# Graph attention kernel: q through bf16 one-hot products, adjacency counted in steps of 250 edges by 10 nodes

### What does this kernel compute?

```python
# attention, for each edge e (8 heads of 8 for q and k, 8 heads of 16 for v)
q = (x @ Wq).reshape(n, H, DQ // H)
k = conv(x[src], edge_attr, edge_sh, ...)       # 64 wide
v = conv(x[src], edge_attr, edge_sh, ...)       # 128 wide
alpha = einsum('ehq,qk,ehk->eh', q[dst], Wdot, k)
attn = softmax of alpha over the edges of one dst
out = segment_sum(attn[..., None] * v, dst) @ Wout
# then, for each of 3 layers
agg = segment_sum(x[src], dst)
h = relu(relu((x + agg) @ W1 + b1) @ W2 + b2);  x = batch norm of h
```

### What does the change do?

q is no longer gathered by edge. It is split into three bf16 parts and kept as 25 blocks of 125 nodes; each of 224 steps (one chunk of 500 edges against one block) loads its block, builds a one-hot of 125 nodes by 500 edges, and 12 small products (4 groups of edges by 3 parts) give the q rows. alpha is made up over the steps, from a ring of 27 chunks of k; 24 steps run after the last slot. The adjacency steps are 250 edges by a window of 10 nodes: 712 of them, taken in 356 pairs, two pairs a slot in the first 156 slots and one pair in the other 44. The stores of the counts are issued by SyncE, not ScalarE.

```diff
-    SK = 4
-    WA = 20
+    JA = 2
+    GA = JA * P
+    NCA = E // GA
+    WA = 10
+    SA = NCA + NWA - 1
+    NPAIR = SA // 2
+    TWO = NPAIR - NC
+    RING = 27
+    QP = 3
...
+            def load_dl(i, q):
+                sp.dma_start(dl[:, q, :], one(dl_v, i)[0, q].partition_broadcast(128)).then_inc(s_dl[q], 16)
+
+            def load_q(s, k):
+                b = sp.value_load(walkB[0:1, 1, bass.ds(s, 1)], min_val=0, max_val=NB - 1)
+                sp.dma_start(q_now[:, k, :], q_table[bass.ds(b, 1)][0]).then_inc(s_q_now[k], 16)
...
+            def puts(m, k):
+                sp.wait_ge(s_narrowed, m + 3)
+                sp.sem_inc(s_pad, 1)
+                for t in range(2):
+                    put(2 * m + t, k, t)
...
+            def slot(i, q, pairs):
+                g = 2 * i + q
+                next_loads(i, q, g)
+                for m, k, seen in pairs:
+                    puts(m, k)
+                next_step(i, q, g)
+                store(i, q)
...
-            def gather_q(q, g):
-                pool.wait_ge(s_idx_q, g + 1)
-                pool.sem_inc(s_pad, 1)
-                for j in range(G):
-                    pool.indirect_dma_start(qg[:, q * G + j, :], None, q_table,
-                                            bass.IndirectOffsetOnAxis(ap=idx_slot[:, q, G + j:G + j + 1], axis=0)).then_inc(s_q_rows[q], 16)
...
-            def count(n, k, x_copied=0):
-                pe.wait_ge(s_marked, n + 1)
-                pe.wait_ge(s_taken, n + 1)
...
+            def count(m, k):
+                pe.wait_ge(s_marked, m + 1)
+                pe.wait_ge(s_taken, m + 2)
+                for t in range(2):
+                    for j in range(JA):
+                        mm = pe.matmul(bank[4][0:P, t * PW:(t + 1) * PW], lhsT=ohl[:, k, t, j, :], rhs=ohp[:, k, t, j, :],
+                                       start=(j == 0), stop=(j == JA - 1))
+                mm.then_inc(s_counted, 1)
+
+            def q_edges(i, k, s):
+                pe.wait_ge(s_ohT, done(s))
+                pe.wait_ge(s_q_now[k], 16 * i + 16)
                 for j in range(G):
+                    for t in range(QP):
+                        mm = pe.matmul(bank[0][0:P, j * DK:(j + 1) * DK], lhsT=ohT[:, k, j * P:(j + 1) * P],
+                                       rhs=q_now[0:P, k, t * DK:(t + 1) * DK], start=(t == 0), stop=(t == QP - 1))
+                mm.then_inc(s_q_edges, 1)
...
+                m, k, seen = pairs[0]
+                count(m, k)
+                if within(g + 2):
+                    pe.wait_ge(s_xTc, done(g + 2))
+                else:
+                    pe.wait_ge(s_qk, g)
+                q_edges(i, q, g)
+                for m, k, seen in pairs[1:]:
+                    count(m, k)
...
-                dve.wait_ge(s_q_rows[q], 16 * G * i + 16 * G)
-                dve.wait_ge(s_k, g + 1)
-                dve.tensor_tensor(kt[:, q, :, :], kt[:, q, :, :], qg[:, q * G:(q + 1) * G, :], ALU.mult).then_inc(s_qk, 1)
...
+            def one_hot(i, q, s):
+                dve.wait_ge(s_dl[q], 16 * i + 16)
+                dve.wait_ge(s_q_edges, two_ago(s))
+                dve.tensor_scalar(ohT[:, q, :], dl[0:P, q, :], iota_col[0:P, :], None, ALU.is_equal).then_inc(s_ohT, 1)
+
+            def alpha(s, keys_made=None):
+                c = dve.value_load(walkB[0:1, 0, bass.ds(s, 1)], min_val=0, max_val=NC - 1)
+                dve.wait_ge(s_q_edges, done(s))
+                dve.wait_ge(s_k, keys_made or 2 * s + 2)
+                dve.tensor_tensor(qk[:, :, :], kt[:, bass.ds(c % RING, 1), :, :].rearrange("p o j k -> p (o j) k"),
+                                  bank[0][0:P, 0:G * DK].rearrange("p (j k) -> p j k", j=G), ALU.mult).then_inc(s_qk, 1)
+                dve.wait_ge(s_qk, s + 1)
+                dve.reduce_sum(part_alpha[:, :], qk[:, :, :].rearrange("p j (h k) -> p (j h) k", h=H), axis=AX_X).then_inc(s_reduced, 1)
...
+                o = alpha_em[:, bass.ds(c * (G * H), G * H)]
+                dve.tensor_tensor(o, o, part_alpha[:, :], ALU.add).then_inc(s_alpha, 1)
...
+                dve.scalar_tensor_tensor(out=cnt[:, k, 0, :], in0=cnt[:, 1 - k, 1, :], scalar=keep[:, bass.ds(2 * m, 1)],
+                                         in1=bank[4][0:P, 0:PW], op0=ALU.mult, op1=ALU.add).then_inc(s_half, 1)
+                dve.wait_ge(s_half, m + 1)
+                dve.scalar_tensor_tensor(out=cnt[:, k, 1, :], in0=cnt[:, k, 0, :], scalar=keep[:, bass.ds(2 * m + 1, 1)],
+                                         in1=bank[4][0:P, PW:2 * PW], op0=ALU.mult, op1=ALU.add).then_inc(s_taken, 1)
...
+                for m, k, seen in pairs:
+                    mark(m, k)
                 if within(g + 3):
                     part3(1 - q, g + 3)
+                one_hot(i, q, g)
                 finish(i, q, g)
+                if before:
+                    drop(before)
+                take(*pairs[0][0:2])
+                alpha(g)
+                for m, k, seen in pairs[1:]:
+                    take(m, k)
```

More of the change, by code:

```diff
@@ L62, in gnn @@
     NG = [(g, min(4, NB - g)) for g in range(0, NB, 4)]
[L63 removed]
+    assert N == NB * P and E == IT * 2 * GE and SA == SK[0] * QA and TWO % 2 == 0 and E == CH * CE and GW * WA == 4 * P
     ctx = ExitStack()
@@ L197, in gnn @@
         turned = bank[1][0:TERMS * A, :].bitcast(BF16)[:, 0:2 * G * PW_T].rearrange("p (r e) -> p r e", r=2 * G)
[L199 to L205, removed]
+        srcR, dstR, hiA, dlA, okA = (bufA[0:QA, k * SK[0] * GA:(k + 1) * SK[0] * GA].rearrange("s (k e) -> s k e", k=SK[0]) for k in range(5))
+        dstRB = alpha_em[0:QB, 0:SK[1] * GE].rearrange("s (k e) -> s k e", k=SK[1])
+        startB = [alpha_em[0:QA, 2000:2000 + NCA], alpha_em[0:QB, 2000 + NCA:2000 + NCA + NC]]
+        junk = alpha_em[0:QA, 2600:2600 + NCA]
         deg0, deg1 = (alpha_em[0:100, 3000 + k * 1000:4000 + k * 1000] for k in range(2))
@@ L336, in store @@
             def store(i, q):
-                sp.wait_ge(s_values, 2 * i + q + 1)
+                sp.wait_ge(s_values, done(2 * i + q))
                 sp.sem_inc(s_pad, 1)
                 sp.dma_start(one(v_v, i)[0, q], vo_rows[:, q, :]).then_inc(s_values_st[q], 16)
[L341 to L346, removed]
             for q in range(2):
@@ L368, in _ @@
[L368 to L371, removed]
+            sp.wait_ge(s_dl_st, 16)
+            for q in range(2):
+                load_dl(0, q)
+            sp.wait_ge(s_qst, 16)
+            sp.wait_ge(s_goal, 1)
+            load_q(0, 0)
+            sp.wait_ge(s_flag, 1)
+            over_sp["reg"] = sp.value_load(flag_i[0:1, 0:1], min_val=0, max_val=1)
+            sp.wait_ge(s_cnt0, 1)
+            for k in range(2):
+                sp.dma_start(adj[:, NWA + 2 + k, :], cnt_bf_rows[:, k, 0, :]).then_inc(s_adj_st[k], 16)
+                sp.dma_start(adj_res[:, NWA + 2 + k, :], cnt_res_rows[:, k, 0, :]).then_inc(s_adj_res_st[k], 16)
@@ new lines, in next_loads, with next_step @@
+            def next_loads(i, q, g):
+                if within(g + 4):
+                    sp.wait_ge(s_idx[q], 16 * i + 32)
+                    sp.sem_inc(s_pad, 1)
+                    load_idx(i + 2, q)
+                    sp.wait_ge(s_rest1, g + 3)
+                    sp.sem_inc(s_pad, 1)
+                    load_es(i + 2, q)
+            def next_step(i, q, s):
+                sp.wait_ge(s_q_edges, one_ago(s))
+                sp.sem_inc(s_pad, 1)
+                load_q(s + 1, 1 - q)
+                sp.wait_ge(s_ohT, done(s))
+                sp.sem_inc(s_pad, 1)
+                load_dl(i + 1, q)
@@ new lines, in slot @@
+            def slot(i, q, pairs):
[5 more added lines that the diff above has]
+                store(i, q)
+            slot(0, 0, [])
+            slot(0, 1, two_pairs(0))
+            with sp.Fori(1, TWO // 2) as i:
+                for q in range(2):
+                    slot(i, q, two_pairs(2 * i + q - 1))
+            slot(TWO // 2, 0, two_pairs(TWO - 1))
+            slot(TWO // 2, 1, one_pair(TWO // 2, 0))
@@ new lines, in _ @@
+            with sp.Fori(TWO // 2 + 1, IT - 2) as i:
+                slot(i, 0, one_pair(i - 1, 1))
+                slot(i, 1, one_pair(i, 0))
+            for i in (IT - 2, IT - 1):
+                slot(i, 0, one_pair(i - 1, 1))
+                slot(i, 1, one_pair(i, 0))
+            for m, k, seen in one_pair(IT - 1, 1):
+                puts(m, k)
+            for k in range(2):
+                sp.wait_ge(s_adj_st[k], 16 * NPAIR + 16)
+                sp.wait_ge(s_adj_res_st[k], 16)
+            with sp.If(over_sp["reg"]):
+                for k in range(2):
+                    sp.wait_ge(s_adj_res_st[k], 16 * NPAIR + 16)
+                sp.sem_inc(s_pad, 1)
@@ L374, in _ @@
+            sp.sem_inc(s_afree, 1)
+            with sp.Fori(IT, SB // 2 - 1) as i:
+                for q in range(2):
+                    next_step(i, q, 2 * i + q)
+            sp.wait_ge(s_q_edges, one_ago(SB - 2))
```

(171 more changed lines are left out.)

274 lines of the change are left out of this document (144 added, 130 removed).

### Where does the old version spend its time?

How to read it: one execution, slowest core, us unless ns; L and a number is a source line. 1 busy time by engine, 2 the same in 40 slices (tenths; PEclk the granted TensorE clock), 3 DMA queues, 4 the chain that set the end, 5 groups by cost and what they waited for, 6 DMA issues and landing times.

```text
span 3630.9 us, 65303 instructions
## 1 busy us (share of the span) xinstructions
PE 2392.4 (66%) x13359; PEld 1760.6 (48%) x13359; DVE 2440.5 (67%) x6228; ACT 1106.2 (30%) x2332; POOL 2335.1 (64%) x1849
## 2 busy tenths in 40 slices
PE   4666666676666666666666666666302777688995
PEld 2555555555554455555555555544202666534442
DVE  5677777777777777777776777776477999812013
ACT  1344444444444444444444444444200000011010
POOL 3688888888888888888888888888101999500000
PEclk7788888888888888888888888888755999888997
DMA  3233333333333333333333333333301666433431
GB/s 74 70 80 80 82 80 79 82 81 79 83 81 78 83 81 78 83 81 82 80 80 82 81 79 83 81 78 82 52 11 43 185 185 186 125 142 151 166 146 46
DMA packets 494930, 333.88 MB, mean 92 GB/s; under 512 B 354063, under 2 KB 417348, under 8 KB 492500
## 3 DMA queue, kind: packets, MB, share of 16 engines
q1 hardware_dynamic: 317348, 169.58, 17.4%
q0 software_dynamic: 103232, 80.71, 10.3%
q10 hardware_dynamic: 74304, 82.94, 7.5%
HBM read 221.40 MB, written 109.82 MB: 91 GB/s over the span
## 4 chain that ended last, share of the span: by engine, by line
POOL 36%; issue 21%; PE 19%; DVE 10%; DMA 6%; ACT 2%; DVEq 2%; another core or an unknown queue 2%; ACTq 1%; SPq 1%; POOLq 0%
POOL qg L451 20%; POOL xg L444 16%; PE bank L857 9%; PE bank L819 5%; DMA qg<-q_table,idx_slot 4%; DMA xg<-in_x_dram,idx_slot 2%; DVE bufP L1197 2%; DVEq L1200 1%; PE bank L752 1%; PE bank L731 1%; SPq L294 1%; DVE bufR L1175 1%; DVE bufR L1173 1%; DVE bufR L1149 1%
## 5 line engine op out<-in xcount | busy, mean ns | idle before, releaser
L444 POOL DMA_INDIRECT xg<-in_x_dram,idx_slot x800 | 975.6, 1220 | 300.5 <-issue 225.6
L451 POOL DMA_INDIRECT qg<-q_table,idx_slot x800 | 1008.4, 1261 | 243.8 <-issue 243.5
L752 PE MATMUL bank<-W2c,bufA 128*125 128x192 f32 x1600 | 501.7, 402 | 438.3 <-DVE alpha_em L1041 438.3
L1048 DVE TENSOR_SCALAR bufR<-iota_pair,pairA 125x500 bf16<-125x500 f16 x1600 | 686.1, 429 | 0.0
L752 PEld LDWEIGHTS bank<-W2c,bufA 128*125 128x125 f32 x1600 | 299.5, 233 | 531.9 <-DVE alpha_em L1041 269.8
L763 PE MATMUL bank<-bufR 125*125 125x500 bf16 x1600 | 489.5, 439 | 94.1 <-ACT bufR L509 91.3
L471 POOL TENSOR_TENSOR bufA<-bufR,alpha_em 125x544 f32<-125x544 f32 x224 | 335.1, 1532 | 241.7 <-issue 239.5
L1039 DVE TENSOR_TENSOR kt<-kt,qg 125x256 f32<-125x256 f32 x200 | 86.3, 432 | 557.0 <-DMA qg<-q_table,idx_slot 557.0
L1047 DVE TENSOR_SCALAR bufR<-iota_p,loA 125x125 bf16<-125x125 bf16 x1600 | 433.7, 271 | 0.0
L754 PE MATMUL bank<-Wlv,bufA 128*125 128x128 f32 x1600 | 425.7, 355 | 0.0
L763 PEld LDWEIGHTS bank<-bufR 125*125 125x125 bf16 x1600 | 228.9, 158 | 284.8 <-ACT bufR L509 197.2
(11 more groups left out here) (215 smaller groups left out, 3075.3 us busy)
## 6 DMA issues: line engine op xcount, KB each, us to landing
v_table<-bufA SPq DMA_DIRECT2D x200, 272.0 KB, 2.3
adj<-bufR ACTq DMA_DIRECT2D x402, 125.0 KB
bufR<-v_table ACTq DMA_DIRECT2D x112, 272.0 KB, 3.0
bufR<-v_table SPq DMA_DIRECT2D x112, 272.0 KB, 3.0
alpha_em<-adj SPq DMA_DIRECT2D x9, 3125.0 KB, 10.0
bufA<-adj SPq DMA_DIRECT2D x9, 3125.0 KB, 10.9
xg<-in_x_dram,idx_slot POOLq DMA_INDIRECT x800
qg<-q_table,idx_slot POOLq DMA_INDIRECT x800, 2.9
```

The lines of the kernel that those rows point to most:

```text
L444: pool.indirect_dma_start(xg[:, q * G + j, :], None, x, bass.IndirectOffsetOnAxis(ap=idx_slot[:, q, j:j + 1], axis=0)).then_inc(s_x_rows[q ...
L451: pool.indirect_dma_start(qg[:, q * G + j, :], None, q_table, bass.IndirectOffsetOnAxis(ap=idx_slot[:, q, G + j:G + j + 1], axis=0)).then_ ...
L752: pe.matmul(pair_bank(j // 2)[:, j % 2, 0:DK + D], lhsT=hidT[:, q, e], rhs=W2c[:, :], start=True, stop=True)
L1048: m = dve.tensor_scalar(ohp[:, k, j, :], iota_pair[0:P, :], pairA[:, bass.ds(n, 1), j], None, ALU.is_equal)
```

### How fast was the old version?

| what | us |
|---|---|
| time, median of 3 | 3636.46 (3636.33 to 3637.85) |
| the profiled execution's own time | 3632.67 |
| its span in the trace | 3630.9 |
| GpSimd busy | 2335.1 |
| VectorE busy | 2440.5 |
| TensorE matmul busy | 2392.4 |
| ScalarE busy | 1106.2 |
| from 230 to 2650 us (most of the loop): GpSimd, VectorE, TensorE, ScalarE busy | 1871.95, 1715.47, 1597.23, 976.00 of 2420 |

### Did it help?

Change in run time: -3.7%.

The changed kernel takes 3504.57 us (3500.96 to 3504.84, 4 runs) against 3637.15 us (3636.33 to 3640.35, 4 runs) before: a ratio of 0.963, 95% interval 0.962 to 0.965, faster by 133 us. The forecast was 3230 us, a gain of about 405 us.

The account below looks back on a forecast made before the run. GpSimd's gathers bound the loop, then VectorE (TensorE in one-pair slots): 156 x 10.2 + 44 x 8.5 = 1965 us against 2480, gain 515, less 80 and about 30; net minus 405, 3230 us, range 3070 to 3420.

Parts of the forecast that it names:

- The bound that goes away: In the loop, GpSimd's eight gathers take 12.6 us a slot; without the four q gathers it needs about 6.1 us.
- The next chain decides. That chain is VectorE's: In the loop, after GpSimd is relieved, VectorE's work sets the pace: 9.6 us, 10.2 with waits, in a two-pair slot.
- strongest risk: In the loop, SyncE's transfers, register loads and handoffs might exceed 12.5 us a slot, giving about 3720 us; slower, chance 0.05.
- VectorE's chain: VectorE's work in a two-pair loop slot: 9.6 us, put at 10.2 us with waits for the q products.
- shorter one-hots: On VectorE in the loop, one-hots shrink from 3.8 us a slot to 2.7 with two pairs, 1.35 with one.
- four dependent takes: On VectorE in a two-pair slot, takes of 0.47 us instead of 0.73, each waiting for the one before: 2.4 us.
- the three steps of alpha: On VectorE in a loop slot, alpha made in three dependent instructions adds 1.5 us.
- A slot with one pair: In 44 loop slots TensorE decides: 3.3 us of edge products plus turn, features, counts and q products, about 8.5 us.
- the old slot: The loop before the change, put at 12.4 us a slot, 2480 us for 200 slots.
- The 24 steps behind the loop: After the last slot, serial steps over one-hot, products and alpha at about 3.4 us each add 80 us.
- Before the loop: Ahead of the slots, the split of q, larger step tables and clearing alpha add about 30 us.
- The stages behind should stay as they are: The stages after the loop were expected to stay unchanged, with no term in the sum.

### Why was the prediction wrong?

The direction was right and the size was not: 133 us of gain where about 405 were forecast.

**The bound that goes away: right.** GpSimd's eight gathers a slot, 12.6 us by its rows and 12.3 us measured, were the pace before. Its wait for indices after the change, 1079 us, shows that it no longer is.

**"The next chain decides. That chain is VectorE's": the step that failed.** The main cause of the small gain is SyncE's in-order stream. After the change it issues ten transfers in a slot with two pairs, five of them behind a register load, and that takes 11.5 us a slot, more than the 10.2 us that the computing engines need. From 700 to 1500 us the chain that ended last lies on SyncE alone. With only the two loads of edge attributes moved from SyncE to ScalarE's queue the kernel took 3243.21 us instead of 3504.57, and SyncE's share of the last chain fell from 45% to 0. With two unused register loads more on SyncE it took 3757.99 us. The prediction listed SyncE's transfers and register loads as its strongest risk, but gave them no term in the sum: it let them count only if they passed 12.5 us a slot and made the kernel slower. They came to 11.5, under the old pace and over the new one. That condition does not follow from its own sum either: with 12.5 us for two pairs and 8.5 for one the sum gives about 3590 us, still faster, and the 3720 us named for the slower case need 13.3 us. A stream between 10.2 and 12.5 us had no place in the argument.

**The cost could be read before the change.** Before the change SyncE already showed 0.3 us for an index load and 0.8 and 0.75 us for the two attribute loads, and ScalarE's count stores showed 0.35 us each. The same trace has the register load of a count store at 0.28 us and its address arithmetic at 0.15. A timeline shows only the issues as lengths: in the kernel after, a count store with its register load and arithmetic takes 1.2 us of the stream where its issue is 0.34. Ten transfers at the issue lengths alone give under 5 us and would have looked harmless; counted from the start of one to the start of the next they fill the slot.

**VectorE's chain: the size was right for two pairs.** The forecast of 10.2 us for a slot with two pairs, made of shorter one-hots, four dependent takes and the three steps of alpha, is what the kernel showed with the two attribute loads moved to ScalarE's queue: 10.22 us. The terms agree too, not only their sum: in one slot of that run the one-hots took 2.9 us (forecast 2.7), the four takes 2.2 (2.4), alpha 1.2 (1.5), the gating products, split, v and k 2.6 (2.7), the one-hot for q 0.3 (0.3), and the rest are waits. But the chain there is not VectorE's alone: from 700 to 1500 us 367 us of it lie on VectorE and 281 on TensorE.

**A slot with one pair: right by luck.** It was put at 8.5 us with TensorE as its bound, and it took 8.74. But SyncE's stream set that pace too: with the two loads moved it fell to 7.54 us, and the chain there lies 183 of 300 us on VectorE and 47 on TensorE. The forecast had neither the bound nor the size that the computing engines need.

**The slots' share of the miss.** With two pairs 156 x (11.53 - 10.2) = 207 us, with one pair about 10, and the old slot was put at 12.4 us instead of 12.3, about 20 more. That is the 240 us by which the loop missed. With the two loads moved, the same 199 slots took 1918.9 us, 531 less than before, where 515 less were forecast.

**The 24 steps behind the loop: right.** They were put at 3.4 us each and 80 us in all; 82 us were added, and 83 with the two loads moved.

**Before the loop: 41.6 us where about 30 were forecast.** Clearing alpha alone took 5.39 us and the split of q six operations of 1.8 to 2.1 us; the rest is not taken apart here.

**"The stages behind should stay as they are": wrong by 19 us.** The products with the adjacency in the three layers read it in windows of 10 nodes now, not of 20; the same 75 products of 500 columns take 17.04 us in place of 16.11, in all 18 full groups, or 0.93 x 18 = 17 us.

**What was not the cause.** ScalarE's wait of 3.9 us a slot for the landing of the count stores looked like the new bound. With four buffers in place of two that wait vanished and the kernel took 3502.28 us, no different from the 3504.57 of the change; ScalarE then waited for its index load, which the same stream issues. TensorE's granted clock was lower after the change too, 0.80 from 160 to 1750 us against 0.86 in the loop before, but with TensorE off the chain from 700 to 1500 us it did not set the pace there.

**The Trainium skill on this.** Trainium Kernel Development and Optimization, section Key Constraints, says that issuing from several engines only saves the sequencer's time of issue; here that time was the bound, and moving two issues saved 261 us. The page DMA: Bandwidth & Descriptors, section Issuing engines are not separate DMA queues, calls this saving usually small beside the transfer itself. For one transfer this trace agrees: the store of v takes 0.36 us to issue and 3.4 us from issue to landing. But the next transfer is issued 0.66 us after it, long before that landing: the transfers overlap, the issues stand one behind the other, and ten of them in one stream with what lies between were the bound. Perfetto Trace Analysis, section What "DMA-bound" means, describes an issuing engine that binds as one whose track is solid with DMA slices. In this trace such a stream had issues in only about 4.8 of 11.7 us (six of 3.48 us together and four of 0.34); the rest was register loads, register arithmetic, semaphore instructions and what lies between instructions. So the measurement differs from that sign: the track was not solid and still had no slack.

### What carries over to other kernels?

Give every engine that issues transfers a term of its own in the sum, counted from start to start of its instructions with their register loads, and compare it with the forecast pace, not with the old one: a stream of 11.5 us is invisible under 12.3 and decides once the aim is 10.2. To find out whether such a stream has slack, add an instruction of known cost to it: if the slot grows by that cost, it has none. Before deepening a buffer because of a long wait for a transfer's landing, look whether the engine that issues the transfer is itself behind: here it was, and the deeper buffer gave nothing. And an engine that receives moved transfers needs the same sum: ScalarE took the two loads without becoming the bound, and became part of it with four stores and their register loads.

### What did the runs show of the hardware?

A register load on SyncE takes 0.27 us as one instruction and 0.56 to 0.68 us of the stream (1.35 us for two in a slot with two pairs, 1.11 in one with one pair). Its own row, from the instructions of the line that loads the window of a count store (duration in ns, least, median, most), in the kernel after:

```profile
L359 SPq TENSOR_LOAD <-goal x712: 262/269/690, 162.8 to 2337.3; - x178
```

The issue of a transfer does not cost the same for each: in the kernel after SyncE's issues of a count store have a median of 0.34 us, those of the two attribute loads 0.86 and 0.75.

The products of the layers became slower on TensorE, perhaps by how their moving operand lies. A group is 75 products of 500 columns of bf16 in both kernels, with 20 adjacent numbers at a time before and 10 after. From the chain in order of time, kernel before and then after:

```profile
3215.92 16.11 PE bank L857 x75
3233.08 16.11 PE bank L857 x75
```

```profile
3067.29 17.03 PE bank L929 x75
3085.39 17.04 PE bank L929 x75
```

A stretch of 70 us in both kernels, from the start of the same group of products (us, busy of each engine, then granted clock, DMA share, GB/s), before and after:

```profile
3233.00:3303.00 70.00, 70.00 (x316) 31.16 (x315) 3.21 (x5) 4.42 (x7) 0.00 (x0) 1.00 0.39 151
```

```profile
3085.00:3155.00 70.00, 70.00 (x298) 29.82 (x297) 3.48 (x6) 4.42 (x7) 0.00 (x0) 1.00 0.39 150
```

TensorE is busy throughout and its granted clock is 1.00, the level of 2.4 GHz, in both, so the clock is not the reason: a product takes 214.8 ns before and 227.2 ns after. That the length of the runs is the reason is argued from what differs between the two kernels; no run changed it alone.
